# The gate of a Mamba block moved from GpSimd to VectorE, with its operand in PSUM, and the side work at new places

## The chip, the cores and the metric

The kernel runs on one core of a Trainium2 chip. The metric is the device time of the whole kernel in microseconds. Below, PE is TensorE, DVE VectorE, ACT ScalarE, POOL GpSimd, and SP the SyncE queue that issues the DMAs.

## The reference

32 images of 128 channels by 32 x 32 go through three layers: a self-attention over the 1024 positions, a two-way Mamba block with a small MLP, and a routed feed-forward in which the 1023 heaviest tokens are processed. In short:

```python
x = softmax(Q.T K / sqrt(c)) V + x                    # per image, 1024 x 1024 scores
t = tokens(x)                                         # 1024 tokens of 128
u = layernorm(t)
for direction in (forward, backward):                 # weights of their own
    xc, z = split(u @ in_proj.T)                      # 256 channels each
    xc = silu(conv4(xc) + conv_b)
    dt, B, C = split(xc @ x_proj.T)
    dt = softplus(dt @ dt_proj.T + dt_b)
    h[t] = exp(dt * A) * h[t-1] + dt * B * xc         # 256 channels x 16 states
    y = sum_over_states(h * C) + xc * Dp              # the skip sum
    y = y * silu(z)                                   # the gate
    m += y @ out_proj.T
t = t + m + mlp(layernorm(m))
t = t + routed_ffn(layernorm(t)) + layernorm(t)
```

## The kernel before

The images run one after the other in a pipeline of three: while the scan of one image runs, the attention of the next one and the closing (MLP, routed feed-forward, output) of the one before are placed beside it. An image is 64 steps: 4 quarters (forward first and second half of the tokens, backward first and second half) of 16 states. Step n does, for one state and 512 tokens:

- ACT and POOL each scale two of four token blocks of u by B (`scale_u`, lines 876 and 1082, tile `ub`), for the step after the next;
- PE turns them into PSUM (`turn_ub`, line 526), 4 transposes for each half of the 256 channels;
- ACT makes the decays (line 864, tile `da`), DVE the recurrences (`scan`, line 1197, tile `h`), two halves;
- POOL multiplies by C (`times_c`, line 1096, tile `g`), and PE adds the result into banks YA (`add_y`, line 530).

`ub`, `da`, `h` and `g` have two buffers each, the C rows four (SP, line 469).

At the end of a quarter the sum y is copied (`keep_y`, line 1205), turned into banks Y and Y+1 (`turn_y`, line 592), summed with xc times Dp (the skip sum, line 1230, DVE), multiplied by silu(z) (the gate, line 1123, POOL; `sz` is made by ACT in line 1028) and projected (`project`, line 606, `w_out`). The same banks Y and Y+1 serve the preparation of the next quarter: the convolution (lines 636 to 644), `w_in` (line 631) and the tap sums (lines 1255 and 1261), the rows of dt, B and C (650), dt itself (669 and 942 to 950) and u (1288, 953).

Every engine runs its own queue in order. An image has 256 slots, four to a step. In a step n, an engine's aside work of slot 4n and 4n+1 stands before or between its own parts of the step, that of 4n+2 and 4n+3 between or behind them. The tables `AT_...` name for each piece of side work the slot in which it is issued; for four quarters they have four entries. They set the order by hand, and semaphores do the rest: a piece whose input is late stops its engine's queue. For DVE slots 4n and 4n+1 stand between the two halves of the scan of step n, 4n+2 and 4n+3 behind the second.

The program is one set-up block, a first image, 30 images in a loop of two rounds of 15, and a last one, with its closing.

## Time and profile before

| | |
|---|---|
| median of 3 runs | 8342.78 us (8341.23 to 8348.9) |
| span of the profiled execution | 8342.4 us (the only time that is given of this execution) |
| PE busy | 7778.2 us, 93% |
| POOL busy | 7494.7 us, 90% |
| DVE busy | 7384.7 us, 89% |
| ACT busy | 7209.6 us, 86% |
| granted clock of TensorE, mean | 0.987 |
| DMA | 72 GB/s |

Busy times of the engines overlap. PE's are modelled: its matmuls are pipelined, so its share is above what it issues.

### The profile page before, as it was taken

What the parts mean: (1) busy time and instruction counts of PE and PEld (TensorE: products, weight loads), DVE (VectorE), ACT (ScalarE), POOL (GpSimd) and SP (SyncE); (2) the same over time, 40 slices, a digit from 0 to 9 for tenths busy, and PEclk for the clock granted to TensorE, in tenths of its full rate; (3) what the DMA queues carried; (4) which work ended last, traced back from release to release, by engine and by line L of the source; (5) the groups of instructions that cost most, each with busy time, mean ns of one, the idle gap of its engine ahead of it and who ended that gap; (6) DMA issues with size and microseconds to landing.
All of it is one profiled execution on the core that took longest, in us unless ns stands there. A gap on an engine that the chain in (4) does not pass through costs nothing. (4 is left out here: it accounts for less than half of the span.)

```text
span 8342.4 us, 152469 instructions
## 1 busy us (share of the span) xinstructions
PE 7778.2 (93%) x53376; PEld 6086.4 (73%) x53376; DVE 7384.7 (89%) x10476; ACT 7209.6 (86%) x12224; POOL 7494.7 (90%) x7020
## 2 busy tenths in 40 slices
PE   6999999999999999999999999999999999999986
PEld 4777777777777777777777777777777777777765
DVE  4899999999899999999988999999899999889885
ACT  5898898898888898888888888988889888889874
POOL 3999999999999999999899999999899999899985
PEclk9999999999999999999999999999999999999998
DMA  1222222222222222222222222222222222222221
GB/s 51 75 65 81 76 75 75 72 72 77 75 74 75 72 72 78 75 74 75 68 76 75 75 75 72 73 77 75 73 75 72 73 76 76 73 71 71 77 71 35
DMA packets 322661, 604.29 MB, mean 72 GB/s; under 512 B 42017, under 2 KB 45026, under 8 KB 321890
## 3 DMA queue, kind: packets, MB, share of 16 engines
q1 hardware_dynamic: 321890, 594.45, 23.0%
q8 instruction: 430, 7.05, 0.3%
q14 instruction: 341, 2.79, 0.1%
HBM read 556.55 MB, written 20.97 MB: 69 GB/s over the span
## 5 line engine op out<-in xcount | busy, mean ns | idle before, releaser
L1096 POOL TENSOR_TENSOR g<-h,c_all 128x1024 f32<-128x1024 f32 x2048 | 4858.1, 2372 | 455.0 <-PE ps L530 250.7
L864 ACT ACTIVATE da<-dt,a_neg 128x512 f32<-128x512 f32 x4096 | 2792.6, 714 | 201.2 <-DVE h L1197 195.6
L1197 DVE TENSOR_TENSOR_SCAN h<-da,ps 128x512 f32<-128x512 f32 x2048 | 2423.9, 1208 | 377.6 <-PE ps L526 219.1
L1197 DVE TENSOR_TENSOR_SCAN h<-da,h,ps 128x512 f32<-128x512 f32 x2048 | 2552.0, 1269 | 127.6 <-PE ps L526 48.6
L526 PE MATMUL ps<-ident,ub 128*128 128x128 f32 x16384 | 2397.3, 276 | 240.4 <-DVE h L1197 221.8
L526 PEld LDWEIGHTS ps<-ident,ub 128*128 128x128 f32 x16384 | 1878.9, 142 | 890.3 <-issue 495.6
L530 PE MATMUL ps<-ident,g 128*128 128x128 f32 x16384 | 2253.8, 275 | 14.5 <-POOL g L1096 11.0
L530 PEld LDWEIGHTS ps<-ident,g 128*128 128x128 f32 x16384 | 1897.9, 142 | 462.6 <-issue 431.4
L1082 POOL TENSOR_SCALAR ub<-u_tok,b_tok 128x256 f32<-128x256 f32 x4096 | 1929.3, 486 | 183.1 <-ACT u_tok L953 99.5
L876 ACT ACTIVATE ub<-u_tok,b_tok 128x256 f32<-128x256 f32 x4096 | 1839.6, 498 | 136.9 <-PE ps L526 121.3
L853 ACT ACT_TABLE_LOAD x446 | 572.2, 1283 | 7.9
L523 PE MATMUL ps<-k_all,q 128*128 128x512 f32 x1024 | 525.7, 606 | 38.7 <-DVE t L1358 37.4
L523 PE MATMUL ps<-v_tok,probs_t 128*128 128x128 f32 x4096 | 534.6, 277 | 15.3 <-ACT probs_t L1001 15.2
L523 PEld LDWEIGHTS ps<-v_tok,probs_t 128*128 128x128 f32 x4096 | 489.2, 192 | 32.1 <-ACT probs_t L1001 30.2
L1346 DVE TENSOR_REDUCE nmax<-ps 128x1 f32<-128x1024 f32 x256 | 308.6, 1205 | 43.3 <-PE ps L523 43.2
L1001 ACT ACTIVATE probs_t<-ps 128x1024 f32<-128x1024 f32 x256 | 259.6, 1014 | 85.0 <-PE ps L526 81.9
L1123 POOL TENSOR_TENSOR xc<-xc,sz 128x512 f32<-128x512 f32 x256 | 324.1, 1277 | 6.2 <-DVE xc L1230 6.2
L1007 ACT ACTIVATE probs<-ps,nmax 128x1024 f32<-128x1024 f32 x256 | 283.1, 1106 | 46.3 <-DVE nmax L1346 46.3
L523 PE MATMUL ps<-tile_b,f_w 128*128 128x512 f32 x512 | 269.3, 620 | 56.5 <-DVE w_col L1303 52.6
L1261 DVE SCALAR_TENSOR_TENSOR ps<-x_proj,w_taps,ps 128x512 f32<-128x512 f32 x384 | 282.9, 737 | 21.5 <-ACT ps L906 14.8
L523 PEld LDWEIGHTS ps<-f_w,hid 128*128 128x128 f32 x2048 | 240.0, 193 | 48.5 <-issue 48.5
L523 PE MATMUL ps<-xc,w_rows 128*64 128x512 f32 x512 | 269.1, 618 | 5.4 <-ACT xc L932 5.4
(130 smaller groups left out, 9368.8 us busy)
## 6 DMA issues: line engine op xcount, KB each, us to landing
c_all<-c_rows SPq DMA_DIRECT2D x2048, 256.0 KB, 3.1
x_in<-in_x SPq DMA_DIRECT2D x32, 512.0 KB, 5.6
t_old<-t SPq DMA_DIRECT2D x32, 512.0 KB, 4.4
out<-tile_b SPq DMA_DIRECT2D x32, 512.0 KB, 2.9
c_rows<-rows SPq DMA_DIRECT2D x128, 32.0 KB, 2.9
w_conv<-in_conv_rows SPq DMA_DIRECT2D x1, 512.0 KB
f_w<-in_f_w SPq DMA_DIRECT2D x2, 256.0 KB
hid<-in_in_proj SPq DMA_DIRECT2D x1, 256.0 KB
```

The lines of the kernel that those rows point to most:

```text
L523: return nc.tensor.matmul(o, a, b, start=first, stop=last)
L526: return nc.tensor.transpose(o, src, ident[:])
L530: return nc.tensor.matmul(o, src, ident[:], start=first, stop=last, is_transpose=True)
L853: nc.scalar.preload_act_table_set(name)
L864: act.activation(da[:, n % 2, half, :], dt[:, slot, half, :], ACT.Exp, scale=a_neg[:, r, half, s:s + 1]).then_inc(da_made, 1)
L876: t = act.activation(ub[:, n % 2, b, :], u_tok[:, slot, b, :], ACT.Copy, scale=b_tok[:, slot, b, s:s + 1])
L1007: act.activation(probs[:], banks(att(i)), ACT.Exp, bias=nmax[:, i:i + 1], accum_out=rowsum[:, i:i + 1]).then_inc(probs_made, 1)
L1082: t = pool.tensor_scalar(ub[:, n % 2, b, :], u_tok[:, slot, b, :], b_tok[:, slot, b, s:s + 1], 1.0, ALU.mult, ALU.mult)
L1096: pool.tensor_tensor(g[:, n % 2, :, :], h[:, n % 2, :, at:at + BANK], c_all[:, n % RING, :].unsqueeze(1).to_broadcast([P, NH, BANK]), ALU.mult
L1123: pool.tensor_tensor(xc[:, slot, half, :], xc[:, slot, half, :], sz[:, slot % NCH, half, :], ALU.mult).then_inc(y_gated, 1)
L1197: dve.tensor_tensor_scan(h[:, n % 2, half, at:at + BANK], da[:, n % 2, half, :], ps[:, DB + half, :], before, ALU.mult, ALU.add).then_inc( ...
L1346: dve.tensor_reduce(nmax[:, i:i + 1], banks(att(i)), AX.X, ALU.max, negate=True).then_inc(max_made, 1)
```

## The change

The gate is removed from POOL. The skip sum now writes its result back into the banks Y and Y+1 instead of into `xc`, and DVE multiplies it there by `sz` and writes `xc`, one instruction for each half, in the slots of `AT_GATE`. Since the sum now stays in PSUM until the gate has read it, the convolution and `w_in` of the next preparation wait for the gate (`y_gated`) where they waited for the skip sum (`y_skip`). Nearly all entries of the slot tables have new numbers; two of them stand below, and three more for the places shown behind the diff.

```diff
-    AT_SKIP = (6, 75, 137, 201)
-    AT_GATE = ((8, 8), (72, 93), (148, 148), (221, 225))
-    AT_CONV = ((6, 6, 7, 10), (73,), (136, 136, 136, 140), (208,))
+    AT_SKIP = (6, 74, 134, 202)
+    AT_GATE = ((7, 7), (75, 75), (134, 138), (202, 207))
+    AT_CONV = ((10, 22, 29, 29), (78,), (135, 135, 139, 143), (206,))
...
-    AT_XT = 3
+    AT_XT = 6
...
-    AT_RANK = (226, 226, 226, 229, 231, 240, 242, 242)
+    AT_RANK = (226, 226, 228, 232, 232, 233, 233, 238)
...
                             if k in closed:
-                                pe.wait_ge(y_skip, since(y_skip, closing(k, NH, NH)))
+                                pe.wait_ge(y_gated, since(y_gated, closing(k, NH, NH)))
...
                             if tap == 0 and k in closed:
-                                pe.wait_ge(y_skip, since(y_skip, closing(k, NH, 1)))
+                                pe.wait_ge(y_gated, since(y_gated, closing(k, NH, 1)))
...
                     def aside(at):
-                        for k in closed:
-                            slot = (k - 1) % QUARTERS
-                            for half in due(AT_GATE[k], at):
-                                pool.wait_ge(y_skip, since(y_skip, closing(k, NH, half + 1)))
-                                if k:
-                                    pool.wait_ge(z_kept, since(z_kept, gates(k - 1, NH, half + 1)))
-                                pool.tensor_tensor(xc[:, slot, half, :], xc[:, slot, half, :], sz[:, slot % NCH, half, :],
-                                                   ALU.mult).then_inc(y_gated, 1)
...
                             for half in range(NH):
-                                dve.scalar_tensor_tensor(xc[:, slot, half, :], xc[:, slot, half, :],
+                                dve.scalar_tensor_tensor(ps[:, Y + half, :], xc[:, slot, half, :],
                                                          d_skip[:, r, half:half + 1], ps[:, Y + half, :],
                                                          ALU.mult, ALU.add).then_inc(y_skip, 1)
+                        for half in due(AT_GATE[k], at):
+                            dve.wait_ge(y_skip, since(y_skip, closing(k, NH, half + 1)))
+                            if k:
+                                dve.wait_ge(z_kept, since(z_kept, gates(k - 1, NH, half + 1)))
+                            dve.tensor_tensor(xc[:, slot, half, :], ps[:, Y + half, :], sz[:, slot % NCH, half, :],
+                                              ALU.mult).then_inc(y_gated, 1)
```

Other places that the prediction speaks of: the second part of `AT_MT` (25 to 40), `LN_POW[1]` (51 to 43), `AT_XC[0]` (31 to 38), `AT_Z[0]` (32 to 38), `AT_GELU` (223, 224, 231, 236 to 224, 227, 229, 232).

The order below is that of a regular image. The line numbers of the changed kernel are 8 lower on DVE up to line 1222, and 2 lower behind the gate.

DVE at the start of an image, before: `h` is the scan, `y_tok` the copy of the finished sum, and the skip sum stands behind the second scan of step 1.

```order
L1205 COPY y_tok<-ps 128x1024
L1197 SCALAR_TENSOR_TENSOR h<-da,ps 128x512
L1230 SCALAR_TENSOR_TENSOR xc<-xc,d_skip,ps 128x512 x2
L1342 TENSOR_TENSOR x_tok<-ps,bv_rows 128x1024
L1197 SCALAR_TENSOR_TENSOR h<-da,ps 128x512 x8
```

And in the changed kernel:

```order
L1197 COPY y_tok<-ps 128x1024
L1189 SCALAR_TENSOR_TENSOR h<-da,ps 128x512
L1222 SCALAR_TENSOR_TENSOR ps<-xc,d_skip,ps 128x512 x2
L1229 TENSOR_TENSOR xc<-ps,sz 128x512 x2
L1189 SCALAR_TENSOR_TENSOR h<-da,ps 128x512 x4
L1340 TENSOR_TENSOR x_tok<-ps,bv_rows 128x1024
```

The gate's two instructions stand directly behind the skip sum, and the sum for x_tok has moved two steps back.

PE at the start of quarter 3 (steps 33 to 35), before: `ub` and `g` are the turns and adds of the steps, `y_tok` the turn of the finished sum, `w_conv` and `w_in` the first matmuls into the banks Y and Y+1.

```order
L526 MATMUL ps<-ident,y_tok 128x128 x8
L526 MATMUL ps<-ident,ub 128x128 x4
L530 MATMUL ps<-ident,g 128x128 x8
L526 MATMUL ps<-ident,ub 128x128 x4
L523 MATMUL ps<-x_pad,w_conv 128x512 x3
L526 MATMUL ps<-ident,ub 128x128 x4
L530 MATMUL ps<-ident,g 128x128 x4
L523 MATMUL ps<-x_pad,w_in 128x512
```

And in the changed kernel:

```order
L526 MATMUL ps<-ident,y_tok 128x128 x8
L523 MATMUL ps<-k_all,q 128x512
L526 MATMUL ps<-ident,ub 128x128 x4
L530 MATMUL ps<-ident,g 128x128 x8
L523 MATMUL ps<-x_pad,w_conv 128x512 x2
L526 MATMUL ps<-ident,ub 128x128 x8
L530 MATMUL ps<-ident,g 128x128 x8
L523 MATMUL ps<-x_pad,w_in 128x512
```

The first two `w_conv` matmuls have moved ahead of the next `ub` turns, and a matmul of the scores stands behind the turn of y.

DVE in steps 60 and 61, before: `compared` and `tied` are the ranking of the tokens.

```order
L1197 SCALAR_TENSOR_TENSOR h<-da,h,ps 128x512
L1314 TENSOR_SCALAR compared,heavier<-w_row,w_col 128x640
L1316 TENSOR_SCALAR compared,heavier<-w_row,w_col 128x384
L1318 TENSOR_SCALAR tied,heavier<-tile_a,w_col 128x128
L1197 SCALAR_TENSOR_TENSOR h<-da,h,ps 128x512
L1314 TENSOR_SCALAR compared,heavier<-w_row,w_col 128x768
L1316 TENSOR_SCALAR compared,heavier<-w_row,w_col 128x256
L1318 TENSOR_SCALAR tied,heavier<-tile_a,w_col 128x128
L1314 TENSOR_SCALAR compared,heavier<-w_row,w_col 128x896
L1316 TENSOR_SCALAR compared,heavier<-w_row,w_col 128x128
```

And in the changed kernel, from step 58 on:

```order
L1314 TENSOR_SCALAR compared,heavier<-w_row,w_col 128x384
L1316 TENSOR_SCALAR tied,heavier<-tile_a,w_col 128x128
L1312 TENSOR_SCALAR compared,heavier<-w_row,w_col 128x768
L1314 TENSOR_SCALAR compared,heavier<-w_row,w_col 128x256
L1316 TENSOR_SCALAR tied,heavier<-tile_a,w_col 128x128
L1189 SCALAR_TENSOR_TENSOR h<-da,h,ps 128x512
L1242 TENSOR_TENSOR m_sum<-ps,m_sum 128x512
L1189 SCALAR_TENSOR_TENSOR h<-da,h,ps 128x512
L1267 COPY b_tok<-ps 128x64
```

Of the eight ranking sets of an image three stood in step 60; now four stand in step 58 between its two scans (the last two of them are shown) and the last one in step 59.

## Rows read from the trace of the kernel before

**Rows 1.** Stretches of one image, its quarters and the whole: length, busy time of each engine.

```profile
core 0: us, PE busy (x) PEld busy (x) DVE busy (x) ACT busy (x) POOL busy (x), PEclk, DMA share, GB/s
5188.30:5248.70 60.40, 56.91 (x383) 43.28 (x384) 52.20 (x67) 50.66 (x86) 59.48 (x57) 1.00 0.31 98
5248.70:5305.70 57.00, 55.10 (x402) 44.73 (x401) 53.94 (x57) 54.10 (x98) 56.83 (x53) 1.00 0.24 76
5305.70:5366.30 60.60, 60.09 (x426) 48.08 (x425) 53.05 (x73) 52.60 (x91) 54.86 (x51) 1.00 0.24 71
5366.30:5440.60 74.30, 68.04 (x464) 52.31 (x463) 71.37 (x133) 67.60 (x112) 62.88 (x62) 1.00 0.19 57
5188.30:5440.60 252.30, 240.13 (x1669) 188.40 (x1670) 230.56 (x327) 224.97 (x384) 234.04 (x220) 1.00 0.24 75
```

**Rows 2.** The same stretches, the gate (line 1123) alone: length, POOL busy.

```profile
5188.30:5248.70 60.40, 2.50 (x2) 1.00 0.31 98
...
5366.30:5440.60 74.30, 2.55 (x2) 1.00 0.19 57
sum 252.30, POOL 10.10; mean POOL 2.52
```

**Rows 3.** Waits in quarter 3, then in quarter 4: total us, times, longest.

```profile
DVE h L1197 <- PE ps L526: 5.0, 3, 3.7
...
POOL g L1096 <- PE ps L530: 5.7, 2, 4.8
```

**Rows 4.** The page's costliest groups: count, busy us, mean ns, idle before.

```profile
L1123 POOL TENSOR_TENSOR xc<-xc,sz 128x512 f32<-128x512 f32 x256 | 324.1, 1277 | 6.2 <-DVE xc L1230 6.2
L1261 DVE SCALAR_TENSOR_TENSOR ps<-x_proj,w_taps,ps 128x512 f32<-128x512 f32 x384 | 282.9, 737 | 21.5 <-ACT ps L906 14.8
```

**Rows 5.** Single lines of the program: duration ns least/median/most, first and last start.

```profile
L1244 DVE TENSOR_TENSOR m_sum<-ps,m_sum x64: 665/670/694, 351.6 to 8257.8; 128x512 f32<-128x512 f32 x64
L1230 DVE SCALAR_TENSOR_TENSOR xc<-xc,d_skip,ps x256: 719/740/749, 201.6 to 8251.5; 128x512 f32<-128x512 f32 x128
L1288 DVE TENSOR_TENSOR u<-ps,xc x128: 1195/1214/1225, 123.9 to 8151.7; 128x1024 f32<-128x1024 f32 x128
```

**Rows 6.** Timeline in quarter 3, around the gate: start us, us, engine, line.

```profile
5326.66 2.52 POOL L1123 TENSOR_TENSOR xc<-xc,sz 128x512 f32<-128x512 f32 x2
5327.48 1.02 PE L523 MATMUL ps<-x_pad,w_z 128*128 128x512 f32 x2
...
5331.46 0.60 PE L530 MATMUL ps<-ident,g 128*128 128x128 f32 x4
...
5333.95 0.60 PE L526 MATMUL ps<-ident,ub 128*128 128x128 f32 x4
...
5334.65 1.22 DVE L1197 TENSOR_TENSOR_SCAN h<-da,ps 128x512 f32<-128x512 f32 x1 [3.71 <-PE ps L526]
```

**Rows 7.** The ranking on DVE, groups by line: busy us, mean ns.

```profile
L1316 DVE TENSOR_SCALAR_CACHE_REDUCE compared<-w_row,w_col 128x1024 bf16<-128x1024 f32 (+7 forms) x256 | 207.3, 810 | 3.7 <-POOL tile_a L1143 2.8 <-DVE w_col L1303 0.3
L1314 DVE TENSOR_SCALAR_CACHE_REDUCE compared<-w_row,w_col 128x128 bf16<-128x128 f32 (+6 forms) x224 | 163.8, 731 | 0.0
L1318 DVE TENSOR_SCALAR_CACHE_REDUCE tied<-tile_a,w_col 128x128 bf16<-128x128 f32 x256 | 87.8, 343 | 0.0
```

**Rows 8.** Stretches of steps 56 to 59 and of 60 to 63, columns as in rows 1.

```profile
5398.10:5419.10 21.00, 19.29 (x113) 12.69 (x113) 20.28 (x42) 19.39 (x28) 19.77 (x20) 1.00 0.20 62
5419.10:5440.60 21.50, 20.32 (x153) 17.01 (x152) 20.41 (x48) 18.16 (x28) 11.97 (x11) 1.00 0.10 37
```

**Rows 9.** Timeline at the start of the image: the turn of x_in, the skip sum.

```profile
5193.81 1.09 PE L526 MATMUL ps<-ident,x_in 128*128 128x128 f32 x8 [1.29 <-DMA x_in<-in_x]
...
5196.25 1.41 DVE L1230 SCALAR_TENSOR_TENSOR xc<-xc,d_skip,ps 128x512 f32<-128x512 f32 x2 [1.28 <-PE ps L526]
```

**Rows 10.** Timeline of POOL in the last steps of the image.

```profile
5432.38 2.37 POOL L1096 TENSOR_TENSOR g<-h,c_all 128x1024 f32<-128x1024 f32 x1 [4.83 <-PE ps L530]
5436.90 0.94 POOL L1082 TENSOR_SCALAR ub<-u_tok,b_tok 128x256 f32<-128x256 f32 x2 [2.14 <-ACT u_tok L953]
```

**Rows 11.** The stretch before the first scan, columns as in rows 1.

```profile
0.00:134.80 134.80, 66.94 (x296) 41.52 (x296) 27.12 (x65) 42.29 (x61) 7.39 (x20) 0.87 0.12 30
```

More of the change, by code:

```diff
@@ L101, in conv_attn_mamba_mod_kernel @@
-    LN_TURN = {0: 203, 1: 185, 2: 213}
-    LN_KEEP = {0: 206, 1: 184, 2: 213}
-    AT_MT = (23, 25)
-    AT_B2 = (82, 113)
-    AT_T1OLD = 34
-    AT_W1 = (188, 189, 195, 195)
-    AT_HID1 = (189, 195)
-    AT_LEAKY = (195, 199)
-    AT_W2 = (199, 200, 200, 200)
-    AT_T2 = 205
-    AT_BASE = (218, 218)
-    AT_W = (216, 217)
-    AT_WKEEP = 218
-    AT_WTURN = 220
-    AT_WCOL = 226
+    AT_YT = (3, 70, 132, 200)
+    AT_SKIP = (6, 74, 134, 202)
+    AT_GATE = ((7, 7), (75, 75), (134, 138), (202, 207))
@@ new lines, in conv_attn_mamba_mod_kernel @@
+    AT_CONV = ((10, 22, 29, 29), (78,), (135, 135, 139, 143), (206,))
+    AT_PROJKEEP0 = ((), (81,), (), (209,))
+    AT_TAPS0 = ((), (86, 88, 90), (), (212, 215, 216))
+    AT_PROJ = (17, 75, 139, 206)
+    AT_PROJKEEP = (21, 78, 141, 208)
+    AT_TAPS = ((31, 35, 37), (86, 91, 91), (146, 150, 153), (218, 220, 222))
+    AT_XC = (38, 90, 151, 227)
+    AT_Z = ((38, 38), (91, 91), (152, 152), (152, 152))
+    AT_ZKEEP = (38, 90, 151, 152)
+    AT_ROWS = ((39, 39), (92, 96), (161, 164), (228, 228))
@@ new lines, in conv_attn_mamba_mod_kernel @@
+    AT_ROWKEEP = (39, 96, 167, 232)
+    AT_M = ((7, 8), (95, 96), (157, 158), (232, 232))
+    AT_MKEEP = (19, 99, 166, 235)
+    AT_B = (41, 98, 167, 233)
+    AT_BKEEP = (44, 101, 171, 237)
+    AT_DT = (41, 98, 168, 235)
+    AT_DTCUT = (47, 103, 173, 238)
+    AT_DTEXP = (45, 101, 172, 234)
+    AT_DTLN = (45, 103, 172, 237)
+    AT_DTMAX = (51, 110, 176, 244)
+    AT_U = (51, 113, 177, 245)
+    AT_DTKEEP = (49, 113, 175, 244)
+    AT_UT = (51, 113, 176, 245)
+    AT_UKEEP = (50, 117, 181, 247)
@@ new lines, in conv_attn_mamba_mod_kernel @@
+    AT_CSTORE = (44, 104, 152, 225)
+    AT_XT = 6
+    AT_XTOK = 14
+    AT_Q = (13, 14)
+    AT_QKEEP = 19
+    AT_K = (20, 21)
+    AT_KKEEP = 25
+    AT_V = (25, 28)
+    AT_VKEEP = 30
+    AT_S = (33, 33, 57, 57, 71, 74, 88, 88, 110, 110, 131, 132, 153, 154, 175, 175)
+    AT_MAX = (38, 62, 78, 96, 119, 138, 159, 179)
+    AT_EXP = (39, 60, 79, 98, 118, 140, 162, 178)
+    AT_PT = (46, 64, 80, 101, 120, 140, 164, 180)
+    AT_PTKEEP = (47, 66, 81, 102, 120, 145, 168, 180)
+    AT_RINV = (47, 67, 86, 104, 125, 140, 166, 185)
@@ new lines, in conv_attn_mamba_mod_kernel @@
+    AT_PV = (49, 55, 68, 68, 83, 84, 106, 106, 124, 128, 146, 150, 172, 172, 183, 183)
+    AT_T1 = (59, 72, 89, 110, 130, 154, 176, 187)
+    LN_STATS = {0: (155, 190), 1: (27, 30), 2: (207, 207)}
+    LN_AGGR = {0: (155, 190), 1: (35, 35), 2: (207, 207)}
+    LN_POW = {0: 194, 1: 43, 2: 208}
+    LN_APPLY = {0: (196, 201), 1: (67, 68), 2: (211, 211)}
+    LN_TURN = {0: 204, 1: 185, 2: 214}
+    LN_KEEP = {0: 207, 1: 184, 2: 214}
+    AT_MT = (23, 40)
+    AT_B2 = (67, 93)
+    AT_T1OLD = 35
+    AT_W1 = (189, 189, 195, 196)
@@ L117, in conv_attn_mamba_mod_kernel @@
+    AT_HID1 = (189, 194)
+    AT_LEAKY = (195, 200)
+    AT_W2 = (200, 200, 201, 201)
+    AT_T2 = 206
+    AT_BASE = (214, 218)
+    AT_W = (218, 218)
+    AT_WKEEP = 221
+    AT_WTURN = 221
+    AT_WCOL = 225
     AT_EARLIER = 219
-    AT_RANK = (226, 226, 226, 229, 231, 240, 242, 242)
+    AT_RANK = (226, 226, 228, 232, 232, 233, 233, 238)
     AT_WK = 244
-    AT_HID = (222, 223, 225, 225, 228, 231, 236, 237)
-    AT_GELU = (223, 224, 231, 236)
-    AT_FFN = (240, 240, 242, 242, 242, 242, 244, 244)
@@ L123, in conv_attn_mamba_mod_kernel @@
-    AT_T3 = (246, 246)
-    AT_OUT = 246
-    AT_OUTKEEP = 248
-    AT_STORE = 242
+    AT_HID = (221, 221, 225, 225, 231, 231, 231, 231)
+    AT_GELU = (224, 227, 229, 232)
+    AT_FFN = (235, 237, 240, 242, 244, 244, 244, 246)
+    AT_T3 = (248, 250)
+    AT_OUT = 252
+    AT_OUTKEEP = 254
+    AT_STORE = 254
     FIRST = SLOTS * 12
```

44 lines of the change are left out of this document (removed).

## The prediction

> **What bounds the kernel now.** I read the page's busy shares first, then the busy time of the engines by stretches of one image, then the waits in those stretches, then the timeline at three places.
>
> The page has no engine that fills the span: all four stand between 86% and 93% busy, and the chain that ended last covers 1% of it, so it says nothing of the steady part. That part is 32 blocks of 64 steps. I take one regular image, from 5188.3 to 5440.6 us, 252.3 us long, cut at its quarters of 16 steps [rows 1]. The reader should see that the tightest engine changes. Quarter 1: POOL is busy 59.48 of 60.40 us. Quarter 2: POOL again, 56.83 of 57.00. Quarter 3: PE, 60.09 of 60.60 (PE busy is modelled and generous). Quarter 4: DVE, 71.37 of 74.30, while POOL stands at 62.88. So an edit is worth what its own quarter makes of it, and the same edit comes four times per image, once in each.
>
> The gate is two POOL multiplies in each quarter, 2.50 to 2.55 us [rows 2]. The waits agree with the table: in quarter 4 POOL's products wait 5.7 us for PE, in quarter 3 DVE's scans wait 5.0 us for PE [rows 3].
>
> **The change, part by part.**
>
> *The gate leaves POOL.* 256 instructions of 1277 ns mean: 324.1 us over the span [rows 4], 10.1 us per image [rows 2]. POOL falls from 234.0 to 223.9 us per image.
>
> *The gate comes to DVE.* The trace has no DVE multiply of PSUM by sz, but it has the same form: a 128x512 fp32 two-tensor operation with one operand in PSUM and one in SBUF, result in SBUF, the sum into m_sum: 665 to 694 ns, median 670 [rows 5]. Bounds: 0.608 us (half of the 128x1024 u product's 1214 ns) and 0.740 us (the skip sum's median) [rows 5]. I take 0.67: 8 x 0.67 = 5.36 us per image, 1.34 us per quarter, 171.5 us for 256. DVE goes from 230.56 to 235.9 us of an image.
>
> The Trainium skill's "Perfetto Trace Analysis", section "Optimizing Scalar/DVE Operations", warns that GpSimd and VectorE share an SBUF read port, so moving work between the two might not help. The skill's "SBUF — State Buffer", section "Who interferes with whom", limits that to VectorE instructions with two SBUF inputs or in a two-port mode. Here the m_sum row, of the gate's form, spreads by 29 ns over 64 instances beside a POOL that is 90% busy, so the trace agrees with the second. What the first would make of the time is rival D.
>
> *The skip sum writes into PSUM instead of SBUF.* The skip sum has 740 ns (median), the tap sums that write PSUM 737 ns mean [rows 4, 5]: nothing; bounds -0.02 and +0.02 us each.
>
> *Banks Y and Y+1 come free later.* The matmuls into them wait for the gate instead of for the skip, 0.67 to 1.34 us later on DVE. The gate stands directly behind the skip in quarter 1, and PE's next matmul into Y is a step later, so nothing. In quarter 3 PE's first two w_conv matmuls stand at slot 135, one slot behind the first gate half at 134: PE waits there, and behind it stand the ub turns for the next step. DVE needs at least 0.67 us for that gate half plus one scan, 1.2 us, before it wants those turns; PE needs 2 x 1.02 + 0.60 us (a fp32 matmul of 512 columns shows as two rows) [rows 6]. It comes out about even: 0 to 1 us per image. In quarter 4 the w_in matmul (slot 206) waits for the second gate half (slot 207), behind the sum for t2: 0 to 1 us. I take 0.3 us for the two.
>
> *The side work is placed anew.* The work is the same: the same 14 activation table loads an image, the same matmuls; only its place moves. Two lumps appear. At steps 8 to 11 POOL gets the second part of the mt sum and the LN power, and ACT two xc activations and a table load that stood earlier. At steps 56 to 59 DVE gets all eight ranking sets where five stood, four of them inside step 58; a set is three rows, 810 + 731 + 343 ns, 1.9 us [rows 7], so DVE has three more, 5.7 us, less one tap sum of 0.74: +4.9. ACT has four gelus there where three stood, with their table loads. Against that, steps 60 to 63 lose the three sets, 5.7 us: before, these four took 21.5 us with DVE at 20.41 and POOL at 11.97, and steps 56 to 59 took 21.0 with DVE at 20.28 [rows 8]. The sum of the eight stays at 40 us for DVE but for the gate. I charge both lumps together 0.3 us per image.
>
> *The input's load.* The turn of x_in moves from slot 3 to slot 6. Before, PE stands there 1.29 us for the DMA [rows 9] with the ub and y_tok turns queued behind it, and DVE then waits 1.28 us for them [rows 9]. That wait goes; what is late next is POOL, which is full in this stretch, so it is counted in quarter 1's gain.
>
> **The sum per image.**
> Quarter 1: POOL gives 2.50, DVE (52.20 + 1.34) isn't near, PE at 56.91 is next. New bound 56.98 by both; I take -2.0 of the possible 2.5.
> Quarter 2: POOL goes from 56.83 to 54.3, but DVE rises from 53.94 to 55.28 and becomes the tightest, with ACT (54.10) and PE (55.10) beside it. At most 57.0 - 55.3 = -1.7; with four engines that close I take -1.2.
> Quarter 3: PE's load is the limit, and it isn't touched. But at 5326.66 the two gates hold POOL 2.52 us, the product g is late by that, its add on PE starts only at 5331.46, the ub turn behind it at 5333.95, and the scan on DVE stands 3.71 us [rows 6]. PE was busy with w_z and with waiting for sz up to the same time, so the most is not 2.52. Between 0 and -2.5: I take -0.6.
> Quarter 4: DVE is the tightest: +1.34; POOL's 2.55 us bring nothing where it waits anyway (4.83 and 2.14 us at a time [rows 10]). I take +1.3.
> Together -2.0 - 1.2 - 0.6 + 1.3 = -2.5; with 0.3 for the banks and 0.3 for the lumps, -1.9 us per image. Times 31 (the first block has no closing in its first quarter): -59 us. Set-up before the first scan (134.8 us) and the 92 us at the end carry none of it: 0, give or take 5 [rows 11]. The profiled span of 8342.4 stands 0.4 us from the median of the runs, so the two are one. 8342 - 59 = **8283 us**.
>
> **The rivals.**
>
> A, more gain (0.18): the free 10 us of POOL and the new places let every quarter run at its fullest engine. DVE then has 235.9 us per image, and before, the fullest engine of each quarter summed to 59.48 + 56.83 + 60.09 + 71.37 = 247.8 of 252.3. After: 56.98 + 55.28 + 59 + 72.7 = 244.0 plus the same 4.5: 248.5, and with quarter 3's 2.5 us given back instead of 1.1, 247.1, -5.2 per image. That is 8342 - 31 x 3.8 to 31 x 5.2, 8224 to 8181: about 8200. For it: POOL is at 98% and more in two quarters. Against: DVE, PE and ACT stand within 1.2 us of each other in quarter 2.
>
> B, no difference (0.15): PE is the real limit: it is the busiest by the page (93%), no matmul is removed, and each wait on DVE is turned into another on PE. Gain 0: 8342. Against: in quarters 1 and 4 PE has gaps of 3.5 and 6.3 us.
>
> C, slower (0.22): DVE is the bound where it matters. Mechanism and place: steps 56 to 63. The ranking lump (four sets, about 7 us, between the two scans of step 58) and ACT's lump of gelu with its table loads delay dt and the decays, so steps 56 to 59 grow by their DVE and ACT load, about 5 us, and steps 60 to 63 don't give it back, because the chain dt, u, u_tok that opens the next image sets them (POOL waited 2.14 us for u_tok before [rows 10]). It decides once less than 0.6 of the 5 us come back: the -1.9 is used up there. With 0.4 back it is +3.0 - 1.9 = +1.1 per image: 8342 + 34 = 8376. Against it: DVE is in order and full through these steps, so work that goes early has to be missing later.
>
> D (0.02): POOL and the gate on DVE hold each other up. POOL then stands 0.67 us for each of the 8 gate instructions, 5.4 us of the 10.1 it was given back, and the gains of quarters 1 and 2 shrink from 3.2 to about 1.5: -0.2 instead of -1.9 per image, 8336; if DVE is the one held, by the 2.37 us of a product, it is 8 x 2.4 = 19 us at most. The m_sum rows that never exceed 694 ns speak against both [rows 5]. This is what the first of the two pages would have.
>
> **How the numbers follow.** The forecast has 0.43, A 0.18: both are faster, 0.61 together, and with the small end of the forecast, within 17 us of before, given to "same": faster 0.60. Same is B and that end: 0.16. Slower is C and D's dearer half: 0.24. For this kernel 0.2% (17 us) is about what a measurement can tell from no change. The range reaches through A's 8200 and to C's 8376; it takes in the unknown costs (gate price -16 to +18 us, banks 0 to +50, quarter 3 0 to -60). 8192 to 8378. The forecast's own range is 8255 to 8320.
>
> **What would show it.** DVE multiply rows at 0.67 us, 256 of them, and POOL busy down by 324 us; DVE busy up by about 170 to 7555. POOL no longer at 98% in quarters 1 and 2. Quarter 1 near 58.4, quarter 2 near 55.8, quarter 4 near 75.6 us. The wait of PE for x_in gone. The regular image at 250.4 us. Wrong, if quarter 4 grows by more than 2.5 us (C), if quarter 1 doesn't shrink though POOL is free (B), or if g's mean leaves 2372 ns (D).

## The result and the profile after

The changed kernel takes 8383.61 us (median of four runs, 8380.61 to 8389.29) against 8342.8 before: ratio 1.0047, 95% interval 1.0032 to 1.0061. It is slower by 41 us. The forecast was 8283 us, and the time lies 6 us above the range.

The profiled execution (8384.41 us, span 8382.6) shows where. The stretches of a regular image, columns as in [rows 1], which they answer; the last two lines answer [rows 8]:

```profile
4969.10:5028.30 59.20, 56.41 (x386) 44.01 (x385) 52.87 (x70) 51.25 (x86) 57.55 (x57) 1.00 0.31 100
5028.30:5086.20 57.90, 56.02 (x410) 45.81 (x409) 54.90 (x60) 55.17 (x99) 53.65 (x49) 1.00 0.23 74
5086.20:5147.50 61.30, 60.37 (x422) 47.63 (x421) 53.75 (x73) 51.82 (x89) 53.81 (x51) 1.00 0.23 72
5147.50:5223.00 75.50, 67.14 (x457) 51.55 (x456) 72.23 (x137) 67.39 (x111) 59.32 (x58) 1.00 0.18 55
4969.10:5223.00 253.90, 239.94 (x1670) 189.00 (x1669) 233.75 (x337) 225.62 (x382) 224.33 (x212) 1.00 0.23 74
...
5180.20:5207.30 27.10, 22.87 (x132) 14.98 (x131) 24.48 (x59) 24.14 (x30) 18.06 (x18) 1.00 0.15 50
5207.30:5223.00 15.70, 15.32 (x130) 14.11 (x129) 15.49 (x32) 12.83 (x23) 10.21 (x10) 1.00 0.17 51
```

POOL gave back its 10 us, DVE's busy time rose by less than forecast, and the image is still longer. The pieces are as priced. The gate's row (duration ns least/median/most, first and last start), then four rows of after (count, busy us, mean ns, idle before), and the first of them as it was before:

```profile
L1229 DVE TENSOR_TENSOR xc<-ps,sz x256: 665/683/689, 201.5 to 8295.5; 128x512 f32<-128x512 f32 x128
```

```profile
L1096 POOL TENSOR_TENSOR g<-h,c_all 128x1024 f32<-128x1024 f32 x2048 | 4856.3, 2371 | 850.3 <-DVE h L1189 603.1
L1259 DVE SCALAR_TENSOR_TENSOR ps<-x_proj,w_taps,ps 128x512 f32<-128x512 f32 x384 | 282.7, 736 | 3.5
L526 PE MATMUL ps<-ident,x_in 128*128 128x128 f32 x256 | 35.0, 282 | 23.5 <-PEq L282 23.5
L523 PE MATMUL ps<-xc,w_rows 128*64 128x512 f32 x512 | 262.3, 614 | 59.0 <-ACT xc L932 59.0
```

```profile
L1096 POOL TENSOR_TENSOR g<-h,c_all 128x1024 f32<-128x1024 f32 x2048 | 4858.1, 2372 | 455.0 <-PE ps L530 250.7
```

The gate takes 0.683 us (0.67 was taken), 5.27 us of busy time in an image; tap sums are unchanged [rows 4], the skip sum into PSUM went from a median of 740 to 751 ns; g's mean of 2371 ns is as before, so D is out. PE's wait for the DMA of x_in [rows 9] is gone. What grew is idle time: POOL's products stand 850.3 us where they stood 455.0, and 603.1 of them for the scan. POOL mostly waits through the time it was given. A new wait of 59.0 us stands ahead of `w_rows`, nearly all of it in quarter 4 (1.8 us an image), where the xc activation moved from slot 223 to 227. One sign of the forecast missed: DVE's busy time is 7490.8 us, 106 more and not 170, though the gate's 256 rows sum to 174; neighbouring records overlap in the trace, and busy time counts an overlap once.

From the starts of the scans, the quarters as means over the regular images (of images 2 to 29 those within 0.9 us of the median; 20 before, 23 after), in us; the image column is the median image:

| | Q1 | Q2 | Q3 | Q4 | image |
|---|---|---|---|---|---|
| before | 60.55 | 57.12 | 60.52 | 74.41 | 252.7 |
| after | 59.18 | 57.96 | 61.26 | 75.62 | 253.9 |
| difference | -1.4 | +0.8 | +0.7 | +1.2 | +1.3 |
| forecast, ahead of the 0.6 for banks and lumps | -2.0 | -1.2 | -0.6 | +1.3 | -2.5 |

Over all 31 images the mean difference is 1.27 us, which makes 39 us, nearly all of the 41. In fours of steps: steps 0 to 3 get 2.35 us shorter (17.04 to 14.69), 8 to 11 get 2.05 longer (14.40 to 16.45), 24 to 27 1.3 longer (14.76 to 16.08), 32 to 35 0.7 longer (14.55 to 15.22); 36 to 43 get 4.4 shorter and 44 to 47 4.4 longer; 48 to 51 get 2.3 longer and 52 to 55 1.3 shorter; 56 to 63 are 42.52 and 42.68, so the lump in steps 56 to 59 was given back.

### The profile page after: what moved, and what is told of

Same layout as the page of the kernel before. It is cut to its first block and busy times, and to the rows that moved or that the text cites. A ratio compares the mean times of both kernels' runs of the same rounds, so it can differ in the third digit from the quotient of the medians.

```text
span 8382.6 us, 152469 instructions
## 1 busy us (share of the span) xinstructions
PE 7769.6 (93%) x53376; PEld 6108.6 (73%) x53376; DVE 7490.8 (89%) x10732; ACT 7229.9 (86%) x12224; POOL 7179.0 (86%) x6764
## 5 line engine op out<-in xcount | busy, mean ns | idle before, releaser
L1096 POOL TENSOR_TENSOR g<-h,c_all 128x1024 f32<-128x1024 f32 x2048 | 4856.3, 2371 | 850.3 <-DVE h L1189 603.1
L523 PE MATMUL ps<-k_all,q 128*128 128x512 f32 x1024 | 500.9, 597 | 23.2 <-DVE t L1356 22.1
L523 PE MATMUL ps<-tile_b,f_w 128*128 128x512 f32 x512 | 251.8, 615 | 51.7 <-ACT hid L980 41.0
L523 PE MATMUL ps<-w_out,xc 128*128 128x128 f32 x2048 | 270.1, 278 | 6.0 <-DVE xc L1229 3.6
```

The costliest lines, as they stand in the source:

```text
L523: return nc.tensor.matmul(o, a, b, start=first, stop=last)
L1096: pool.tensor_tensor(g[:, n % 2, :, :], h[:, n % 2, :, at:at + BANK], c_all[:, n % RING, :].unsqueeze(1).to_broadcast([P, NH, BANK]), ALU.mult
```

## The experiments

"Q1 +1.7" is the regular images' difference from the kernel before. "Clock" counts, of 29 images, those in which the granted clock falls to 0.5 (1.2 GHz) somewhere in steps 50 to 57 of the profiled execution; below, such a stretch of low clock is called a spell. A spell lengthens quarter 4, and stands in that column too.

| run | us | ratio (95%) | Q1 | Q2 | Q3 | Q4 | clock |
|---|---|---|---|---|---|---|---|
| before | 8343 to 8348 | 1 | 0 | 0 | 0 | 0 | 10 |
| after | 8383.6 | 1.0047 (1.0032-1.0061) | -1.4 | +0.8 | +0.7 | +1.2 | 7 |
| e1 gate alone | 8503.0 | 1.0196 (1.0179-1.0213) | +1.7 | +1.1 | +1.0 | +3.4 | 22 |
| e2 places alone | 8576.8 | 1.0294 (1.0273-1.0315) | +1.4 | +2.2 | +1.4 | +1.8 | 21 |
| e3 new places, no gate | 8359.0 | 1.0020 (1.0009-1.0030) | -1.9 | +0.8 | +0.6 | +1.1 | 6 |
| e4 old places, no gate | 8332.3 | 0.9984 (0.9974-0.9994) | +0.1 | -0.2 | 0.0 | +0.6 | 16 |
| e5 x_in turned later | 8324.3 | 0.9970 (0.9960-0.9980) | -0.7 | 0.0 | 0.0 | +1.0 | 22 |
| e6 first quarter of after, rest of before | 8314.7 | 0.9965 (0.9951-0.9979) | +0.1 | -0.1 | 0.0 | -0.1 | 0 |
| e7 after, w_out of Q4 earlier | 8448.3 | 1.0126 (1.0109-1.0143) | -1.5 | +0.8 | +0.8 | +3.1 | 14 |
| e8 after, Q2's chain later | 8403.7 | 1.0067 (1.0051-1.0084) | -1.3 | +1.4 | +0.8 | +1.1 | 4 |
| f1 before, less TensorE | 8316.5 | 0.9967 (0.9956-0.9979) | -0.6 | 0.0 | -0.6 | +1.2 | 28 |
| f4 after, less TensorE | 8363.1 | 1.0023 (1.0013-1.0032) | -2.0 | +0.8 | +0.8 | +1.1 | 5 |
| f2 e6, gate on POOL | 8414.9 | 1.0087 (1.0070-1.0104) | +1.7 | 0.0 | 0.0 | +1.0 | 28 |
| f3 e6, w_conv spread | 8386.9 | 1.0053 (1.0036-1.0069) | +1.1 | -0.1 | +0.1 | +1.3 | 21 |
| g3 e6, w_conv early | 8420.7 | 1.0086 (1.0070-1.0103) | +1.5 | -0.1 | 0.0 | +2.5 | 26 |
| g1 before, less VectorE | 8330.5 | 0.9981 (0.9972-0.9991) | +0.1 | -0.3 | 0.0 | +0.5 | 15 |
| g2 after, less VectorE | 8379.4 | 1.0035 (1.0024-1.0047) | -1.4 | +0.8 | +0.7 | +1.2 | 6 |
| h1 after, less TensorE in Q2, Q3 | 8336.7 | 0.9993 (0.9983-1.0003) | -1.3 | +0.1 | +0.3 | +1.1 | 3 |
| h2 before, the same | 8315.9 | 0.9967 (0.9955-0.9978) | +0.3 | -0.4 | -1.3 | +1.0 | 24 |

In the images without any low clock Q4 takes 74.32 us in before and 75.47 in after, but 74.27 in e4 and e5, 74.32 in f1, 74.34 in f3, 74.26 in h2, 74.08 in g1 and 74.46 in g3: there what the column has above 0 is the clock, but for 0.1 us at most. In e1 it is 75.17, so +0.9 and not +3.4 (few images are left for this: 5 in e1, 3 in g3, 2 in h2, 1 in f1).

### The two halves of the change, and the gate left out (e1 to e4)

e1 is before with the gate on DVE directly behind the skip sum, other places old:

```diff
-    AT_GATE = ((8, 8), (72, 93), (148, 148), (221, 225))
+    AT_GATE = ((6, 6), (75, 75), (137, 137), (201, 201))      # on DVE, from PSUM
```

> The kernel before with the gate moved to VectorE and its operand in PSUM, each gate half directly behind its skip sum; every other slot as before. Theory L (VectorE's load): the 5.4 us an image that VectorE gets are what costs, wherever the side work stands: 8375 to 8400. Theory P (the places): the gate itself gains, as POOL is full in quarters 1 and 2 (-2.0 and -1.2 us an image), and the new slots lose it again: 8290 to 8325. The rival that the change is neutral apart from the places has 8343.

e2 is after with the gate back on POOL from SBUF, all new places kept:

```diff
-                            dve.tensor_tensor(xc[:, slot, half, :], ps[:, Y + half, :], sz[:, slot % NCH, half, :], ALU.mult)
+                                pool.tensor_tensor(xc[:, slot, half, :], xc[:, slot, half, :], sz[:, slot % NCH, half, :], ALU.mult)
```

> The changed kernel's slots, all of them, with the gate still on GpSimd and the skip sum in SBUF, as before the change. Theory L: VectorE is rid of 5.4 us an image, so at or under the kernel before, 8300 to 8345. Theory P: the slots are the loss and POOL has its 10.1 us on top: 8420 to 8460.

e3 is after and e4 is before, both without the product with silu(z):

```diff
-                                pool.tensor_tensor(xc[:, slot, half, :], xc[:, slot, half, :], sz[:, slot % NCH, half, :],
-                                                   ALU.mult).then_inc(y_gated, 1)
```

> The changed kernel's slots with the gate left out altogether (the product with silu of z isn't computed; the skip sum writes xc and its semaphore stands for the gate's). Against the changed kernel this takes 0.67 us x 8 from VectorE. Theory L: nearly all of 5.4 us an image comes back, -130 to -165 us: 8220 to 8255. Theory P: VectorE's load costs only where it is full, quarter 4 and parts of 2: -40 to -80 us, 8300 to 8345.

> The kernel before, its slots, with the gate left out altogether (the product with silu of z isn't computed). Against the kernel before this takes 10.1 us an image from POOL and nothing from VectorE. My forecast had 2.0 + 1.2 + 0.6 us of it on the path, and 0 in quarter 4: -118 us, 8225. If POOL's queue was not what set quarters 1 and 2, as the result suggests, -30 us or less: 8310 and above.

Each half alone is far worse than both, and above every range written for it: no theory of e1 or e2 reached 8503 or 8577. e3 too lies above both of its ranges; of the four only e4 (8310 and above, if POOL's queue did not set quarters 1 and 2) was met. Who waited for the gate (us, times), in e1, then in e2:

```profile
L1229 DVE TENSOR_TENSOR xc<-ps,sz x256: 677/682/691, 201.7 to 8419.4; 128x512 f32<-128x512 f32 x128
...
  PEld ps L523: 106.8, 96
  PE ps L523: 83.9, 96
```

```profile
L1123 POOL TENSOR_TENSOR xc<-xc,sz x256: 1256/1275/1327, 203.8 to 8475.3; 128x512 f32<-128x512 f32 x128
...
  PEld ps L523: 94.1, 32
  PE ps L523: 86.2, 31
```

In e1 PE stops 96 times, 0.9 us each in the mean, for banks that the old places want back at once, in quarters 1, 2 and 3. But the banks aren't shown to be the cause. The steps with the gate grow by 1.7, 1.2 and 1.2 us (steps 1, 18 and 34), and in quarter 4, where PE waits for no gate, step 50 grows from 3.72 to 4.87 us all the same. In after, too, the gate makes its step longer (step 18 takes 5.10 us, 3.93 in e3), where PE doesn't wait for it. The gate's 1.36 us stand on DVE ahead of a scan in every quarter; the orders differ in whether the next steps give that back. After's do in quarter 2 (steps 20 and 21 take 6.16 us, 7.31 in e3); in e1 steps 20 to 23 give back 0.2 (14.81, 14.99 in before). In e2 it is one wait an image, 2.7 us: `w_out` at slots 7 and 8 stands before POOL's product, and the ub turns stand behind it in PE's queue. In after PE waits for the gate only 3 times in the whole program, 4.2 us in all, so its moved slots avoid this wait. The rest of what e2 loses was not traced.

e4 is the decisive one: it shows what the POOL time of the gate is worth in the old order. Its profile shows POOL relieved and the quarters no shorter; columns as in [rows 1], first two quarters of an image:

```profile
4936.80:4996.90 60.10, 56.72 (x382) 43.11 (x383) 52.00 (x66) 50.46 (x86) 56.81 (x55) 1.00 0.31 99
4996.90:5054.10 57.20, 55.32 (x404) 44.95 (x403) 54.32 (x59) 54.28 (x98) 54.67 (x51) 1.00 0.24 75
```

POOL was at 98% and more in both [rows 1]; with 2.7 and 2.2 us of its busy time gone the quarters stay at 60.1 and 57.2. Its profiled execution is 11 us shorter than before's: the blocks before and after the 31 images take 13 less, the images 3 more. The Trainium skill's "Perfetto Trace Analysis", section "Identifying the Most-Contended Engine", says to take the engine with the highest occupancy and optimize it first, for POOL by its busy share. In these two quarters that would have been POOL, and taking all 324 us of the gate off it [rows 4] gave 16: the trace disagrees.

e3 against after prices the gate on DVE in its new surroundings, its hold on the banks included: 0.5 us in Q1, none in Q2, 0.1 in Q3, 0.1 in Q4, and 25 us between the medians. e3 against e4 prices the places: neither has a gate, and they differ in nothing but the slots. The new places make Q1 2.0 us shorter, Q2 1.1 and Q3 0.6 longer, and Q4 1.1 longer in the images without low clock. So Q2 to Q4 have their losses without any gate.

### Which piece of the places (e5 to e8)

e5 is before with only x_in's turn and what hangs on it later; e6 takes after's first quarter, gate on DVE included, and leaves the other three quarters as before; e7 and e8 move one chain in after:

```diff
-    AT_XT = 3             # e5 and e6
+    AT_XT = 6
-    AT_XTOK = 7           # e5; in e6 14
+    AT_XTOK = 10
-    AT_Q = (7, 8)         # e5; in e6 (13, 14)
+    AT_Q = (11, 12)
+    ON_DVE = (0,)         # e6: the quarters with the gate on DVE
-    AT_M = ((7, 8), (95, 96), (157, 158), (232, 232))         # e7
+    AT_M = ((7, 8), (95, 96), (157, 158), (228, 228))
-    AT_B = (41, 98, 167, 233)                                 # e8, with the rest of the chain up to dt
+    AT_B = (41, 101, 167, 233)
```

> The kernel before with only the turn of x_in moved from slot 3 to 6 (and behind it the sum for x_tok from 7 to 10 and the q matmuls from 7, 8 to 11, 12); the gate stays on GpSimd. Theory W (in-order waits: TensorE stood 1.3 to 1.6 us an image for the x_in DMA with the ub turns behind it, and that, not POOL's load, set steps 0 to 3): -1 to -1.6 us an image, 8293 to 8317, steps 0 to 3 from 17.0 to about 15.6 us. Theory L (POOL is full there, so only its load counts): no change, 8335 to 8350.

> The kernel before in quarters 2 to 4, with the gate on GpSimd there; quarter 1 has the gate on VectorE and the changed kernel's slots up to slot 30, but from there on (taps, xc, z, rows, dt, the MT sum, LN power) those of before. Theory W (each stretch has its own waits, and the stretches add up): steps 0 to 7 as in the changed kernel (28.8 against 31.9 us), steps 8 to 15 as before (28.6, not 30.4), so -2.5 to -3.1 us an image: 8245 to 8270. Theory L (a load taken from one engine shows up wherever the other is full): the gain is given back in quarter 2, 8310 to 8345.

> The changed kernel with the projection of quarter 4 (two times eight w_out matmuls) at slot 228 as before, not 232, so that the sum into m_sum (slot 235) doesn't stand on VectorE for TensorE (2.2 us an image). Theory W: most of that comes back, -1 to -2.2 us an image, 8315 to 8352. Rival (TensorE's own sum of work sets steps 56 to 59; the wait moves to another instruction): 8378 to 8390.

> The changed kernel with the m_sum, B and dt chain of quarter 2 3 to 4 slots later, as before the change (102, 101, 105, 102, 107, 105, 105). Theory W: the two waits on VectorE there (m_sum for TensorE 1.05 us, b_tok for TensorE 0.51 us an image) go and steps 24 to 27 fall from 16.1 towards 14.8: -1.0 to -1.3 us an image, 8343 to 8353. Rival (TensorE's work in these steps sets them): 8378 to 8390.

e5 takes 0.7 us from Q1 (steps 0 to 3 go from 17.04 to 15.79, 4 to 7 rise by 0.5). e6 brings steps 0 to 3 to 14.98 and makes 8 to 11 16.73, though POOL's mt sum and ACT's xc stand as before: that pile in after isn't the one the prediction named. So e6's Q1 has no gain left, its regular image is 0.1 us from before's, and it is 28 us faster mostly by losing less to the clock (below), and by 3.6 us in the last block. By time it met theory L (8310 to 8345), but the place where the gain went back is steps 8 to 11, not quarter 2; e5 lies between its two ranges. e7 and e8 lie above all of theirs: they made their stretches longer (Q4 by 1.9 us over after, steps 24 to 27 from 16.08 to 16.63). The waits I had read as causes there were not.

### Taking work from one engine at a time (f1, f4, g1, g2, h1, h2)

f1 (before) and f4 (after) leave out two of four `w_conv` matmuls in Q1 and Q3; g1 and g2 put 12 of 18 tap sums of an image on one column; h1 and h2 make `w_rows` and `w_dt` of Q2 and Q3 narrow:

```diff
+                            if 0 < tap < KCONV - 1:           # f1, f4
+                                continue
+                            wide = BANK if tap == 0 else 1    # g1, g2: DVE's taps
+                            cols = QUAD if k in (1, 2) else BANK   # h1, h2: 32 columns, not 512
```

> The kernel before without the two middle taps of the convolution on TensorE in the first and third quarter (that part of the sum is not computed): 8 matmuls of 128x512 fewer in an image, some 3.4 us of TensorE by the spacing of their starts (0.43 us each), nothing else. Theory T (TensorE's in-order queue sets the first and the third quarter, where it is busy 14.58 of 14.58 us in steps 32 to 35 and 14.6 of 15 in steps 4 to 7; POOL being full there only keeps step with it): the two quarters are 1.0 to 1.7 us shorter each, steps 32 to 35 by most of it, 60 to 110 us in the program: 8235 to 8285. Theory P (POOL, busy 99% of steps 4 to 7 and 16 to 23, sets them): within 15 us of before, 8325 to 8355.

> The changed kernel without the two middle taps on TensorE in the first and third quarter (that part of the sum is not computed), as f1 does to the kernel before. Theory T (TensorE's queue sets the changed kernel too, its gain and losses are where its work piles up): 60 to 110 us under the changed kernel, 8275 to 8325, steps 8 to 11 shorter by 0.8 or more. Theory V (VectorE with the gate is now the bound): under 30 us, 8355 to 8385.

> The kernel before with VectorE's convolution taps on one column instead of 512 but for the first of each three (those terms of the sum are not computed): 12 instructions of 0.74 us in an image become short ones, some 7 us of VectorE's 230.6, 2.4 us in the second and the fourth quarter and 1.2 us in the two others. Theory N (no engine bounds the kernel by itself; what is taken from one comes back by a third or less, as 3.4 us of TensorE gave 1.2 and 10.5 us of POOL 0.4): an image is 0.5 to 2.5 us shorter, 8265 to 8325. Theory D (VectorE's scan chain sets the second quarter, where it idles 0.53 to 0.77 us in four steps): the second quarter alone is 1.8 us or more shorter, an image 5 us or more, under 8200.

> The same on the changed kernel, whose VectorE also makes the gate. Theory N: 8305 to 8365, an image 0.5 to 2.5 us shorter, like before. Theory D' (with the gate VectorE has become the bound, and this is why the second and third quarter lost): the second and third quarter are 1.5 us or more shorter each, the time falls by 150 us or more, to under 8235, and the changed kernel gains at least twice what the kernel before gains from the same cut.

> The changed kernel with the two w_rows and the two w_dt matmuls of the second and the third quarter on 32 columns instead of 512 (the rest of these products is not computed): 8 matmuls of an image, some 0.4 us of TensorE each by the spacing of their starts, 3.2 us in all, out of steps 23, 24 and 40 to 42; VectorE, ACT and POOL keep all their work. Theory T2 (steps 24 to 27, 16.08 us with the gate, without it and without VectorE's taps, and steps 40 to 43 are TensorE's piles, busy 15.94 and 14.16 us): steps 24 to 27 are 0.8 to 1.4 us shorter, steps 40 to 43 0.8 to 1.6, an image 1.8 to 2.8: 8290 to 8330. Theory O (no work taken from any one engine shows): each under 0.3 us, 8360 to 8390.

> The same on the kernel before: 3.2 us of TensorE out of steps 23, 25, 37, 38 and 41. Theory T2: steps 36 to 43 (TensorE busy 18.1 of 18.1 and 15.9 of 16.4 us) are 1.2 to 1.8 us shorter, steps 20 to 27, where POOL is as full as TensorE, 0.3 to 1.0, an image 1.5 to 2.6: 8265 to 8300, if the granted clock does not fall in more images than before. Theory O: under 0.3 us each, 8325 to 8350.

DVE's busy time of an image fell by 6 us in g1 and g2 (230.6 to 224.5, 233.8 to 227.9), 0.5 a tap sum, eight of them in Q1 to Q3. What came back there, where the clock doesn't disturb:

| taken from | us taken in Q1-Q3 | back, on before | back, on after |
|---|---|---|---|
| POOL, the gate (e4) | 7.6 | 0.1 | |
| DVE, tap sums (g1, g2) | 4.0 | 0.2 | 0.0 |
| PE, `w_conv` (f1, f4) | 3.4 | 1.2 | 0.6 |
| PE, `w_rows` and `w_dt` (h2, h1) | 3.2 | 1.4 | 1.2 |

g2 settles the rival that DVE had become the bound: 6 us less of its work an image, and no quarter moves by 0.1. h1's median is 47 us under after's, of which the quarters' 1.2 us an image are 37. Of the ranges, f4 met theory V's by time only (g2 rules VectorE out), g1 and g2 lie above all of theirs, f1, h1 and h2 between the two. So the theory of a single bound failed in size (no run reached its 60 to 110 or 1.8 us); in these two orders TensorE's work gives back a fifth to nearly a half of what is taken, the work of the two others next to nothing. A part of TensorE's return may be order too: a matmul that is gone also stands ahead of nothing. The place of the Q2 loss, steps 24 to 27, columns as in [rows 1]: before; after; e3, without the gate; g2, with less DVE; h1, with less PE; e8, with a part of the chain in before's slots:

```profile
5278.50:5293.30 14.80, 14.54 (x118) 12.35 (x117) 13.40 (x17) 14.32 (x26) 14.63 (x14) 1.00 0.26 76
```

```profile
5057.50:5073.60 16.10, 15.96 (x120) 12.85 (x119) 14.54 (x18) 14.97 (x26) 13.58 (x14) 1.00 0.19 59
```

```profile
4527.80:4543.90 16.10, 15.96 (x119) 12.85 (x120) 14.54 (x18) 14.97 (x26) 13.56 (x14) 1.00 0.21 61
```

```profile
5059.00:5075.10 16.10, 15.95 (x120) 12.85 (x120) 14.54 (x18) 14.97 (x26) 13.05 (x13) 1.00 0.17 54
```

```profile
5052.60:5068.00 15.40, 13.98 (x119) 12.83 (x120) 14.41 (x18) 14.83 (x26) 13.59 (x14) 1.00 0.20 65
```

```profile
3788.30:3804.90 16.60, 16.46 (x124) 13.12 (x123) 14.57 (x19) 15.39 (x27) 14.31 (x14) 1.00 0.24 68
```

16.10 us with or without gate or taps, PE busy 15.96, and shorter only when PE gets less. What PE does more there than before, by groups (busy us, mean ns, idle before), before, then after:

```profile
L523 PE MATMUL ps<-v_tok,probs_t 128*128 128x128 f32 x11 | 1.6, 275 | 0.0
L523 PE MATMUL ps<-xc,w_rows 128*64 128x512 f32 x3 | 1.5, 592 | 0.0
```

```profile
L523 PE MATMUL ps<-xc,w_rows 128*64 128x512 f32 x4 | 2.1, 618 | 0.0
L523 PE MATMUL ps<-v_tok,probs_t 128*128 128x128 f32 x16 | 1.9, 275 | 0.0
```

A product of the probabilities with v, which before reached into step 28, now stands in step 27 as a whole (slot 110 became 106), and half of `w_rows` came from step 23. Inside the stretch, the timeline of after (start us, us, engine, line, what; idle before):

```profile
5061.99 1.07 PE L523 MATMUL ps<-xc,w_rows 128*64 128x512 f32 x2
...
5063.00 0.66 PE L526 MATMUL ps<-ident,ub 128*128 128x128 f32 x4
5063.49 0.60 PE L530 MATMUL ps<-ident,g 128*128 128x128 f32 x4
5064.02 0.43 PE L660 MATMUL ps<-ident,rows 32*128 32x32 f32 x4
5064.29 1.60 PE L523 MATMUL ps<-rows,w_dt 16*128 16x512 f32 x4
5065.82 0.66 PE L530 MATMUL ps<-ident,g 128*128 128x128 f32 x4
5066.65 2.38 POOL L1096 TENSOR_TENSOR g<-h,c_all 128x1024 f32<-128x1024 f32 x1 [1.97 <-PE ps L530]
```

After puts a `w_rows` half, the turn of rows and both `w_dt` into step 24, the last two between two halves of g's add. Before, they stood in steps 23 and 25. The half add at 5065.82 comes behind 1.6 us of `w_dt`, g's buffer is held, and POOL stands 1.97 us: the very stretch in which it had been full. In before a half add comes behind `w_dt` too (1.1 us), and POOL stands 0.2 us. The waits of these steps (us in total, times, longest), after, then h1:

```profile
POOL g L1096 <- PE ps L530: 2.0, 1, 2.0
```

```profile
POOL g L1098 <- DVE h L1191: 1.6, 3, 0.9
...
POOL g L1098 <- PE ps L530: 0.2, 1, 0.2
```

The wait for PE goes, one for the scan takes most of its place, and 0.7 us came back. That isn't yet 0.7 of the 1.3 lost: the same work taken from before gives 0.5 us in the same steps (h2, 14.76 to 14.27). And e8, which puts the turn of rows and `w_dt` back into before's slots, is the nearest test of their place: it made the stretch 0.55 us longer, with PE busy 16.46. So it is shown that the new order costs 1.3 us here without gate or DVE load, and that PE's load counts; which of the moved pieces costs it is open, and no run put the product with v or the `w_rows` half back.

### Only the first quarter (f2, f3, g3)

f2 is e6 with the gate back on POOL; f3 and g3 move `w_conv`'s taps in e6:

```diff
-    ON_DVE = (0,)
+    ON_DVE = ()                                   # f2, with AT_GATE[0] (8, 8) and AT_M[0] (14, 15)
-    AT_CONV[0] = (10, 22, 29, 29)
+    AT_CONV[0] = (10, 14, 18, 22)                 # f3, with AT_S back at 28, 29
+    AT_CONV[0] = (10, 11, 13, 29)                 # g3
```

> The kernel of the run e6 (the first quarter in the new places up to slot 30, 8314.7 us), but the gate of that quarter on POOL from SBUF as in the kernel before, and w_out of the closing quarter in slots 14 and 15 so that it finds its product. It tells apart what in e6 was the place and what the gate. Theory S (what e6 won is x_in's transposes standing behind work that needs no DMA, not the gate): 8305 to 8330. Theory G (VectorE's gate is what won in the first quarter): the first quarter is 0.7 us or more longer than in e6, 8335 to 8360.

> The kernel of the run e6 with the four taps of the convolution at slots 10, 14, 18 and 22 (they stand at 10, 22, 29, 29) and the first two score products back at slots 28 and 29. Theory T (the 16.7 us of steps 8 to 11 are TensorE's own pile of work, 16.5 of 16.7 us busy): some 1.7 us of its work leave steps 8 to 11, which come down to 15.0 to 15.6; steps 4 to 7 rise by 0.5 to 1.0, the first quarter is 0.3 to 1.0 shorter: 8285 to 8305. If the pile is only moved (TensorE was full in steps 4 to 7 as well), the quarter is the same and the time is 8305 to 8320.

> The kernel of the run e6 with the four taps on TensorE at slots 10, 11, 13 and 29 (they stand at 10, 22, 29 and 29), the rest as it is: 1.7 us of TensorE's work leave steps 5 and 7 for steps 2 and 3, where it has 2 us free in steps 0 to 3. If TensorE's piles set steps 4 to 11, the first quarter is 0.5 to 1.2 us shorter (8275 to 8300); if they are set by which instruction waits for which, it is within 0.3 us or longer, as in f3 (8310 to 8390).

f2's Q1 is 1.6 us longer than e6's: in this order the gate on POOL costs two thirds of its 2.5 us, if `w_out`, which had to move with it to slots 14 and 15, costs nothing (it waits for the gate once, 3.4 us). Steps 0 to 3 and 4 to 7, first e6, then f2:

```profile
4925.30:4940.20 14.90, 12.88 (x101) 11.11 (x102) 13.94 (x14) 11.32 (x20) 13.74 (x14) 1.00 0.48 147
4940.20:4955.00 14.80, 14.80 (x97) 11.27 (x96) 12.72 (x21) 12.38 (x21) 14.80 (x14) 1.00 0.24 73
```

```profile
4986.40:5001.80 15.40, 12.49 (x89) 9.61 (x89) 12.74 (x12) 12.29 (x22) 15.40 (x15) 1.00 0.45 142
5001.80:5017.30 15.50, 15.50 (x107) 12.45 (x108) 12.71 (x20) 11.51 (x19) 15.50 (x15) 1.00 0.19 69
```

So POOL's fill counts there, once x_in is out of the way, and didn't in e4, where PE stood for x_in in the same steps. Of f2's theories G has the quarter right (over 0.7 us), S is wrong; the time, 100 us over e6's, lies above G's 8360: 1.6 us an image make 50 of them, and the clock in 28 images some 36. f3 and g3 fail, with 8387 and 8421, above both ranges of each: taps moved out of the pile, the PE work crowded in steps 8 to 11, made Q1 1.0 and 1.5 us longer, and steps 8 to 11 hardly shorter (16.57 and 16.71). PE's busy time in steps 8 to 11 fell to 15.6 and 15.8, so the pile isn't its volume alone. What holds them at 16.7 stays open.

## Why the prediction was wrong

**Failing step: quarters 1 and 2 were sized by POOL's fill** ("POOL gives 2.50", "what is late next is POOL, which is full"). POOL's sum didn't set the time there: e4 takes the whole gate away, 5 us of POOL in the two quarters, and they change by +0.1 and -0.2 where the forecast had -3.2. A reading that fits, and that no run tests by itself, is that in a loop of buffers two deep POOL kept pace with what the others delivered. The waits of [rows 3] were read for quarters 3 and 4 only; I never asked what would hold the scan in 1 and 2.

**Second failing step: "the side work is placed anew" at 0.3 us for both lumps.** The slots alone (e3 against e4) are worth -2.0 us in quarter 1 and +2.8 in the three others. From -1.9 forecast to +1.3 measured are 3.2 us: quarter 2 missed by 2.0, quarter 3 by 1.3, quarter 1 by 0.6, quarter 4 by -0.1, less the 0.6 that had been charged apart.

**Quarter 1, -2.0, measured -1.4.** Near in number, and that is luck. Not POOL's 2.50 made it but two causes that need each other: x_in's turn out of PE's way (alone, e5: -0.7) and the gate off POOL (alone, e4: +0.1; with x_in out of the way, f2 against e6: 1.6). The gate costs 0.5 back on DVE (e3 against after), and the pile in steps 8 to 11 took 2.05 where both lumps had 0.3. Its cause wasn't POOL's and ACT's pieces: e6 has it without them, and all of its gain in steps 0 to 7 goes there.

**Quarter 2, -1.2, measured +0.8.** "DVE becomes the tightest" is wrong (g2, e3). The loss is in the new places (e3 has all of it), and steps 24 to 27 are its place (+1.3): PE has 1.4 us more to do there, less PE work shortens them (h1) and less DVE work doesn't (e3, g2). I had charged the new places by POOL's, ACT's and DVE's load and called PE's part "the same matmuls": same in sum, not in place. Which piece costs it is open (e8).

**Quarter 3, -0.6, measured +0.7.** "PE's load is the limit" holds in before: h2 gives 1.3 us here and f1 0.6, for 1.6 and 1.7 us less PE work (in after h1 gives 0.5 and f4 nothing). The stall of 3.71 us did shrink, to 1.3 at most, with steps 36 to 43 4.4 us shorter, but the dt chain slipped a step and steps 44 to 47 took the 4.4 back. What is left, the +0.7, stands in steps 32 to 35; e3 has 0.3 of it there without a gate and 0.6 in the quarter. Its cause isn't settled. The new slots also made a wait that the forecast didn't look for: the store of the C rows stands at slot 152 (171 before), the rows are ready at slot 167 (158 before), SP stands 14.3 us for them with the next loads of C behind it, and POOL waits 2.09 us at step 43:

```profile
SPq L476 <- ACT rows L938: 14.3, 1, 14.3
```

```profile
4621.28 2.37 POOL L1096 TENSOR_TENSOR g<-h,c_all 128x1024 f32<-128x1024 f32 x1 [2.09 <-DMA c_all<-c_rows]
```

Whether that costs time, no run shows.

**Quarter 4, +1.3, measured +1.2: right for a wrong reason, so by luck.** e3 has +1.1 there without any gate on DVE. The 1.36 us of the gate cost 0.1; the rest is the places of steps 48 to 55, not traced to a piece. Rival C's mechanism didn't occur: the ranking lump was given back, all but 0.2 us. Its sign came true by other causes.

**The banks, 0.3:** in after's slots PE stands 4.2 us for the gate in the whole program, 0.1 an image; with nearer slots 0.9 us a time (e1), of which it isn't shown what reaches the quarter. **The gate's price, 0.67:** measured 0.683. **D:** excluded by g's mean and by the gate's spread of 24 ns. **B** is nearest to what the runs show: PE's work is the one that gives time back, and its order can also lose, which B didn't have. **C** was near in time (8376), by none of its mechanism.
